# Four blocks of an eight-stage transformer kernel rewritten: layernorms, linear products, head normalisation and context sums

## The chip, the cores and the metric

The kernel runs on one core of a Trainium2 chip. Its time is device microseconds from start to end, and the median of several executions is compared. Each kernel is also executed once under the hardware profiler. The views shown come from that one execution, and its own time stands beside them.

## The reference

Four layers, each an attention and a feed-forward, both on the layernorm of x and added to x. There are 32 sequences of 100 tokens, 128 features, and a context of 1444 keys for each sequence. Cut to what the change touches:

```python
def layernorm(x, eps=1e-5): return (x - x.mean(-1)) / sqrt(x.var(-1) + eps)

# attention of layers 0 to 2: 16 heads of 8 features
q, k, v = heads(LN(x) @ Wq), heads(ctx @ Wk), heads(ctx @ Wv)
out = softmax(mask(q @ k.T / sqrt(8))) @ v        # [B, 16, 100, 8]
x = x + out @ Wo + bo
# (layer 2 is causal, so only the first 100 keys count)

# feed-forward of layer 1: three blocks
h = LN(x)
for blk in range(3):
    y = h @ dequant(2 * blk) + bias
    y = layernorm(y) * gamma[blk] + beta[blk]
    y = gelu(y)
    h = y @ dequant(2 * blk + 1) + bias + h
x = x + h

# attention of layer 3: y is LN(x); twice a linear attention, 8 heads of 16 features
def mhla(xq, xk, xv, W):
    Q, K, V = xq @ Wq, xk @ Wk, xv @ Wv           # [b, h, s, 16]
    A = softmax(K / 2, axis=-1).T @ V             # [b, h, 16, 16], sum over the keys
    return (softmax(Q / 2, axis=-1) @ A) @ Wo.T   # heads joined
y = ln(y + mhla(y, y, y, W1), g1, b1)
y = ln(y + mhla(y, ctx, ctx, W2), g2, b2)
y = ln(y + silu(y @ E1.T @ D1.T) @ E2.T @ D2.T, g3, b3)
x = x + y

# feed-forward of layer 3, 512 hidden features
h = gelu(LN(x) @ ternary(W_fc).T)
x = x + (layernorm(h) * ln_w + ln_b) @ ternary(W_proj).T
```

## The kernel before

x stays on the chip as `xT`, 128 features on the partitions and all 3200 tokens in the free dimension, in float32, with a second array `yT` of that shape. Most loops run over eight chunks of `CH` = 400 tokens, as 400 float32 columns fit one PSUM bank. The eight stages (attention 0, feed-forward 0, and so on) stand one behind the other. Within a stage each function opens a block, inside which every engine has its own instruction list and waits on semaphores. At the end of a block all engines meet. So the order of blocks is that of the calls, and nothing of a block starts before the last one has ended. There is no scheduler: the order on each engine is the order in which the code is written.

`layernorm` (lines 138 to 269) is called 15 times, once of them over four feature tiles at once (`tiles=4`, a layernorm over 512 features). For each chunk TensorE forms the mean by a product with a matrix of 1/128, which puts it on all partitions (`mu`, L167). VectorE subtracts it (`center`), ScalarE squares (`sq`), and TensorE sums the squares over the features. In that sum the squares are the stationary operand and one column of the means' matrix is moving (L175), so a chunk's variances come out as four columns of 100 partitions, one token each. ScalarE takes the square root, VectorE the reciprocal (`invert`), for four chunks at a time. To bring the result to all partitions, GpSimd (L230), for two chunks VectorE, writes four diagonal matrices of 100 x 100 per chunk (`diag`). A product with ones spreads them (`spread`, L186). VectorE then multiplies (`scale`), and ScalarE applies gain and bias where there are such (L220).

`linear` (L271 to L316) is called ten times. It loops four times over pairs of chunks. With one output tile (`mt` = 1) it uses two PSUM banks, and TensorE waits for the move out of a bank before it fills it again.

`normalize_heads` (L928) runs at the end of the attentions 0 to 2. The attention loop leaves unnormalised heads and their denominators in device memory (`sums`). The block loads the denominators as 128 partitions of 400 tokens, inverts them, stores them to device memory (`inv_dram`), and loads them back with each head's row broadcast to its eight partitions (`inv`). VectorE scales the heads, and TensorE forms the output product for each chunk.

`context_sums` (L1784) forms A for the context: 16 loop rounds of two sequences, each of 6 steps of 512 keys (`TG` = 4 tiles of 128 keys). In a step TensorE projects keys and values into one PSUM tile `kv` (four products of 256 columns, L1832). VectorE takes each head's maximum, subtracts it (L1870), ScalarE exponentiates, VectorE sums, inverts, and scales the values out of PSUM (L1887). TensorE then multiplies all 128 key features with all 128 value features (L1842), and `take` (L1893) keeps the diagonal blocks of 16 x 16. The tiles of keys and values have 3 buffers, so have the PSUM tiles. `project` for step k + 2 stands ahead of the sums of step k.

## Time and profile before

| what | value |
|---|---|
| three executions | 3838.55, 3850.44, 3833.4 us, median 3838.55 |
| profiled execution, its own time | 3833.08 us |
| its span | 3831.3 us, mean granted TensorE clock 0.863 |
| busy: PE, PEld | 2963.5 us (77%), 1922.5 us (50%) |
| busy: DVE, ACT, POOL | 2289.6 us (60%), 1584.1 us (41%), 286.4 us (7%) |
| DMA | 351.19 MB, mean 92 GB/s |

PE is TensorE's products, PEld its loads of stationary operands, which overlap with products. DVE is VectorE, ACT is ScalarE, POOL is GpSimd, SP the engine that issues most transfers. The span runs from the first to the last instruction. The granted clock is the share of TensorE's full clock that the chip gave it. A float32 product shows as two passes, each with its load.

The largest groups of instructions on the page belong to the attention loops of layers 0 and 1. Between and behind them stand the blocks of the change, so shares of the whole span say little about one of these blocks. They are read as stretches: a stretch is given by its two ends in microseconds from the start of the span. A row for a stretch has its ends and length, then the busy time of each engine in it with the number of its instructions, the granted clock, the busy share of the DMA engines and GB/s. In a timeline, neighbouring instructions of one kind are joined into one row, with their count behind an x. The idle time before it stands in brackets, with what ended it.

### The profile page before, as it was taken

The numbers are of one execution on the slowest core, as the hardware profiler recorded it, in microseconds if no ns is written. First come the engines' busy times: TensorE is split into PE (matmuls) and PEld (weight loads), VectorE is DVE, ScalarE is ACT, GpSimd is POOL, SyncE is SP. The second block draws the span as 40 slices with busy tenths as digits, with TensorE's granted clock in tenths as the row PEclk, the third lists the DMA queues.
The fourth block names the chain that finished last, engine by engine and source line by source line (L and its number), as shares of the span: only waits on it lengthen the run. The fifth ranks groups of instructions, "written<-read, shape, count | busy, mean of one in ns | idle before, by whom it ended". The sixth has DMA issues, their size and how long they took to land. (4 is left out here: it accounts for less than half of the span.)

```text
span 3831.3 us, 77799 instructions
## 1 busy us (share of the span) xinstructions
PE 2963.5 (77%) x32132; PEld 1922.5 (50%) x32132; DVE 2289.6 (60%) x4031; ACT 1584.1 (41%) x3335; POOL 286.4 (7%) x230
## 2 busy tenths in 40 slices
PE   5689995627856989999999985775375879998867
PEld 3356663314532555555556553333263457765445
DVE  3477774685436777878878772333543379975332
ACT  2355553314431555556656554242142222223332
POOL 2300000003440000000000000110200000011100
PEclk8899998858986999999989998786687589998887
DMA  3845552005987567566666571002442022200000
GB/s 121 264 88 102 100 100 66 7 0 226 417 332 104 92 95 104 96 98 104 100 94 104 89 105 45 8 0 95 71 86 66 1 81 82 80 17 1 1 6 18
DMA packets 232831, 351.19 MB, mean 92 GB/s; under 512 B 127867, under 2 KB 169807, under 8 KB 227723
## 3 DMA queue, kind: packets, MB, share of 16 engines
q1 hardware_dynamic: 229906, 331.72, 39.1%
q10 hardware_dynamic: 2592, 14.75, 0.9%
q8 instruction: 243, 3.98, 0.5%
q14 instruction: 90, 0.74, 0.1%
HBM read 222.71 MB, written 122.77 MB: 90 GB/s over the span
## 5 line engine op out<-in xcount | busy, mean ns | idle before, releaser
L865 ACT ACTIVATE probs<-score 128x400 f32<-128x400 f32 (+1 forms) x2048 | 889.5, 504 | 729.3 <-PE score L816 528.5
L889 DVE TENSOR_REDUCE row_max<-score 100x2 f32<-100x1024 f32 (+1 forms) x768 | 858.9, 1157 | 277.4 <-PE score L804 276.5
L804 PE MATMUL score<-k_pack,q_blk 97*100 97x512 bf16 (+1 forms) x2048 | 622.5, 392 | 140.2 <-DMA q_blk<-q_split 79.8
L816 PE MATMUL score<-q_blk,k_pack 103*128 103x200 bf16 (+1 forms) x4096 | 607.5, 256 | 48.7 <-DMA q_blk<-max_rows 37.6
L816 PEld LDWEIGHTS score<-q_blk,k_pack 103*128 103x128 bf16 (+1 forms) x4096 | 361.4, 100 | 317.0 <-ACT probs L865 59.0
L834 PE MATMUL acc<-probs,v_ext 128*9 128x100 f32 x16384 | 472.9, 256 | 30.6 <-issue 30.4
L834 PEld LDWEIGHTS acc<-probs,v_ext 128*9 128x9 f32 x16384 | 338.1, 92 | 136.5 <-issue 124.2
L804 PEld LDWEIGHTS score<-k_pack,q_blk 97*100 97x100 bf16 x2048 | 204.3, 129 | 292.0 <-issue 115.6
L893 DVE CUSTOM_DVE_ANT_0 score<-score,qm_bias 100x420 f32<-100x420 f32 x512 | 290.2, 625 | 99.1 <-PE score L804 98.7
L230 POOL TENSOR_TENSOR diag<-ident,rs 100x400 f32<-100x400 f32 x90 | 78.5, 899 | 2980.1 <-DVE rs L242 2979.4
L1832 PE MATMUL kv<-w2kv,ctx 128*128 128x256 f32 (+1 forms) x768 | 189.9, 387 | 5.7 <-DMA ctx<-in_ctxT 5.7
L540 PE MATMUL kb<-ctx,wk 128*128 128x420 f32 (+1 forms) x256 | 120.5, 594 | 66.9 <-DMA ctx<-in_ctxT 66.6
L820 PE MATMUL score<-ident_b,qm_bias 100*128 100x400 bf16 (+1 forms) x512 | 171.3, 335 | 0.0
L175 PEld LDWEIGHTS var<-mean,sq 128*100 128x100 f32 x1152 | 137.9, 190 | 52.0 <-issue 29.8
L1857 ACT ACTIVATE keys<-keys 128x512 f32<-128x512 f32 x96 | 60.4, 629 | 217.9 <-DVE keys L1870 217.9
L1832 PEld LDWEIGHTS kv<-w2kv,ctx 128*128 128x128 f32 (+1 forms) x768 | 132.1, 185 | 34.0 <-issue 10.6
L610 POOL TENSOR_TENSOR k_part<-k_rest,k_part 128x420 bf16<-128x420 f32 (+1 forms) x64 | 125.5, 1963 | 189.2 <-DVE k_part L584 189.2
L549 PEld LDWEIGHTS vb<-wv,ctx 128*128 128x128 f32 (+1 forms) x1024 | 120.2, 183 | 29.4 <-issue 20.5
L599 DVE SCALAR_TENSOR_TENSOR k_rest<-kb,bk,k_part 128x512 f32<-128x512 f32 (+1 forms) x96 | 63.5, 713 | 116.8 <-ACT k_part L564 116.5
L549 PE MATMUL vb<-wv,ctx 128*128 128x128 f32 (+1 forms) x1024 | 133.0, 277 | 0.0
L175 PE MATMUL var<-mean,sq 128*100 128x1 f32 x1152 | 128.3, 236 | 0.1
L1842 PE MATMUL acc<-vals,keys 128*128 128x128 f32 (+1 forms) x768 | 118.4, 293 | 8.0 <-DVE vals L1887 3.7
(304 smaller groups left out, 3667.8 us busy)
## 6 DMA issues: line engine op xcount, KB each, us to landing
k_pack<-k_split SPq DMA_DIRECT2D x192, 361.0 KB
v_ext<-v_ext SPq DMA_DIRECT2D x64, 864.0 KB, 10.0
ctx<-in_ctxT SPq DMA_DIRECT2D x64, 722.0 KB, 13.3
k_split<-k_part SPq DMA_DIRECT2D x32, 1083.0 KB, 13.0
k_pack<-k_split SPq DMA_DIRECT2D x192, 105.0 KB, 4.0
sums<-acc_sb SPq DMA_DIRECT2D x96, 200.0 KB, 3.2
v_ext<-v_ext SPq DMA_DIRECT2D x64, 288.0 KB, 4.2
k_split<-k_part SPq DMA_DIRECT2D x32, 315.0 KB, 4.3
```

The costliest lines, as they stand in the source:

```text
L175: ins = pe.matmul(var[i // G][0:S, col:col + 1], sq[i % NSQ][:, t, S * k:S * (k + 1)], mean[:, 0:1], start=t == 0, stop=t == tiles - 1)
L540: pe.matmul(kb[j % 4][:, 0:w], wk[:, :], ctx[n % 3][:, k * KC:k * KC + w], start=True, stop=True)\
L549: ins = pe.matmul(vb[j % 4][0:w, t * P:(t + 1) * P], ctx[n % 3][:, s:s + w], wv[:, :], start=True, stop=True)
L610: pool.tensor_tensor(parts[v][:, 2, :], rest[v][:, :], parts[v][:, 1, :], ALU.subtract).then_inc(k3_made, 1)
L804: ins = pe.matmul(banks[0:S, a, 0:w], q_blk[v][0:R_MASK + 1, p, a, :], k_pack[v][0:R_MASK + 1, p, k * KC:k * KC + w], start=True, stop=True)
L816: ins = pe.matmul(bank[0:w, 2 * S * pp:2 * S * (pp + 1)], k_pack[v][:, 2 * x + pp, t * KT:t * KT + w], q_blk[v][:, 2 * x + pp, :, :].rearr ...
L820: ins = pe.matmul(bank[0:w, 0:4 * S], qm_bias[:, t * KT:t * KT + w], ident_b[:, :, :].rearrange("q k c -> q (k c)"), start=False, stop=Tru ...
L834: ins = pe.matmul(acc[32 * g:32 * g + HD + 1, S * x:S * x + S], v_ext[v][0:w, t, 4 * x + g, :], probs[0:w, t % 2, x, g * S:(g + 1) * S], s ...
L865: act.activation(probs[0:w, t % 2, x, :], score2[unit % 3][0:w, 0:4 * S], ACT.Exp).then_inc(exps, 1)
L889: dve.tensor_reduce(row_max[:, :, p, k], banks[0:S, :, 0:w], AX.X, ALU.max).then_inc(score1_used, 1)
L893: ins = dve.tensor_tensor_reduce(s, s, qm_bias[:, k * KC:k * KC + w], 1.0, -3e38, ALU.add, ALU.max, row_max[:, a, p, k:k + 1])
L1832: ins = pe.matmul(kv[g][0:w, t, :, :], ctx[u][:, s:s + w], wkv[:, :], start=True, stop=True)
```

## The change

Four functions get other code, and three small arrays come from outside as constants.

- **layernorm.** The squares become the moving operand, a chunk in two halves of 200 tokens. The stationary operand `mean_rows` has 32 columns, of which one holds 1/128 and the rest are zero, so each product writes 32 partitions: the first half's sums in the first row of a group of 32, the second half's in the second. The four chunks of a half of the layernorm write the four groups of 32 partitions of one bank, two chunks in turn. Square root and reciprocal run on 128 partitions x 200 columns, for four chunks. The spread reads one of the two rows through a selector (`row_to_all`). GpSimd has no work in it any more. With `func`, gain, bias and the activation are one instruction. The feed-forward of layer 1 passes Gelu there, in place of three blocks with the activation alone.
- **linear.** No loop, and eight banks in turn.
- **normalize_heads.** The inverses stay where they are. Eight selector matrices (`pick_rows`, 512 KB) are loaded ahead of the heads, and TensorE spreads each chunk's inverses into PSUM with one product.
- **context_sums.** ScalarE copies the values out of PSUM (`raw`), GpSimd scales them. The sums multiply only blocks of 32 key features with the same 32 value features, as four products in four column groups. Buffers of keys and values are six, and `project` runs three steps ahead.

```diff
     def load_all(self, ctx):
...
+                sp.dma_start(self.mean_rows[:, :, :], d["mean_rows"]).then_inc(loaded, 16)
+                sp.dma_start(self.row_to_all[:, :, :], d["row_to_all"]).then_inc(loaded, 16)
...
     def layernorm(...)
-                def variances(i):
-                    pe.wait_ge(squared, i + 1)
-                    for k in range(K):
-                        for t in range(tiles):
-                            col = K * (i % G) + k
-                            ins = pe.matmul(var[i // G][0:S, col:col + 1], sq[i % NSQ][:, t, S * k:S * (k + 1)], mean[:, 0:1],
-                                            start=t == 0, stop=t == tiles - 1)
+                def variances(q):
+                    pe.wait_ge(squared, 2 * q + 2)
+                    for t in range(tiles):
+                        for u in range(2):
+                            for i in (2 * q, 2 * q + 1):
+                                ins = pe.matmul(var[i // HALF][group(i), 0:HC], mean_rows[:, u, :],
+                                                sq[i % NSQ][:, t, u * HC:(u + 1) * HC], start=u == 0 and t == 0,
+                                                stop=u == 1 and t == tiles - 1, skip_group_check=True)
                     ins.then_inc(var_ready, 1)
 
                 def spreads(i):
...
+                    pe.wait_ge(inverted, i // HALF + 1)
                     if i >= 3:
                         pe.wait_ge(scaled, i - 2)
-                    pe.matmul(spread_ps[i % 3][:, 0:CH], self.ones[0:S, :], diag[i % G][:, :, :].rearrange("q k s -> q (k s)"),
-                              start=True, stop=True).then_inc(spread, 1)
+                    for u in range(2):
+                        ins = pe.matmul(spread_ps[i % 3][:, u * HC:(u + 1) * HC], self.row_to_all[group(i), u, :],
+                                        rs[group(i), i // HALF, :], start=True, stop=True, skip_group_check=True)
+                    ins.then_inc(spread, 1)
 
                 for i in range(NC):
                     means(i)
-                    if i >= 2:
-                        variances(i - 2)
-                    if i == NC - 1:
-                        spreads(0)
...
+                    if i in (3, 5):
+                        variances((i - 3) // 2)
+                variances(2)
+                spreads(0)
+                spreads(1)
+                variances(3)
+                for i in range(2, NC):
                     spreads(i)
...
-                            act.activation(y, y, ACT.Identity, bias=beta[:, t:t + 1], scale=gamma[:, t:t + 1]).then_inc(shifted, 1)
+                            act.activation(y, y, func, bias=beta[:, t:t + 1], scale=gamma[:, t:t + 1]).then_inc(shifted, 1)
...
+                for i in range(HALF + 2):
                     center(i)
                 invert(0)
+                for i in range(HALF + 2, NC):
                     center(i)
                 scale(0)
+                scale(1)
                 invert(1)
...
     def normalize_heads(self, sums, wo, bo):
...
+                sp.dma_start(pick[:, :, :], self.d["pick_rows"]).then_inc(pick_in, 16)
                 for s in range(4):
                     sp.dma_start(yT[32 * s:32 * s + 32, :], groups[:, 0:HD, s, :]).then_inc(heads_in, 16)
-                sp.wait_ge(inverted, 1)
-                sp.dma_start(inv_dram.rearrange("h (k w) -> h k w", w=W), den[:, :]).then_inc(inv_out, 16)
-                sp.wait_ge(inv_out, 16)
-                for k in range(4):
-                    n = N // 4
-                    sp.dma_start(inv[:, k * n:(k + 1) * n], inv_dram[:, k * n:(k + 1) * n].unsqueeze(1).to_broadcast([H, HD, n]))\
-                        .then_inc(inv_in, 16)
...
+                def widen(k):
+                    if k >= 4:
+                        pe.wait_ge(scaled, k - 3)
+                    pe.matmul(wide[k % 4][:, 0:CH], pick[:, k, :], den[:, :], start=True, stop=True).then_inc(widened, 1)
...
-                self.layernorm(z, z, gamma=gamma[:, k:k + 1], beta=beta[:, k:k + 1])
-                self.on_scalar(z[:, :, :], z[:, :, :], ACT.Gelu)
+                self.layernorm(z, z, gamma=gamma[:, k:k + 1], beta=beta[:, k:k + 1], func=ACT.Gelu)
...
     def context_sums(...)
                     for t in range(TG):
                         w = keys_of(TG * g + t)
-                        ins = pe.matmul(acc[u][:, 0:P], keys[g][0:w, t, :, :].rearrange("q h e -> q (h e)"),
-                                        vals[g][0:w, t, :, :].rearrange("q h e -> q (h e)"),
-                                        start=g == 0 and t == 0, stop=g == G - 1 and t == TG - 1)
+                        for j in range(4):
+                            ins = pe.matmul(acc[u][32 * j:32 * j + 32, 0:32],
+                                            keys[k][0:w, t, 2 * j:2 * j + 2, :].rearrange("q h e -> q (h e)"),
+                                            vals[k][0:w, t, 2 * j:2 * j + 2, :].rearrange("q h e -> q (h e)"),
+                                            start=g == 0 and t == 0, stop=g == G - 1 and t == TG - 1, skip_group_check=True)
...
+                        act.activation(raw[k][:, :, :, :], heads(kv[k % G][0:KT, :, 1, :]), ACT.Copy).then_inc(copied, 1)
...
+                        pool.wait_ge(copied, K * i + (G + k + 1))
+                        pool.wait_ge(inverted, K * i + (k + 1))
+                        pool.tensor_tensor(vals[k][:, :, :, :], raw[k][:, :, :, :], wide(total[k]), ALU.mult).then_inc(vals_made, 1)
...
-                    dve.wait_ge(inverted, n)
-                    dve.tensor_tensor(vals[g][:, :, :, :], heads(kv[g][0:KT, :, 1, :]), wide(total[g]), ALU.mult).then_inc(vals_made, 1)
```

TensorE's list in the first layernorm, before. `mu` are the means, `var` the variances, `spread` the inverses on all partitions; the number behind x counts neighbouring instructions of one kind.

```order
L167 MATMUL mu_8<-xT,mean 128x400
L175 MATMUL var_10<-mean,sq 100x1 x4
L186 MATMUL spread_9<-diag,ones 128x400
L175 MATMUL var_10<-mean,sq 100x1 x4
L186 MATMUL spread_9<-diag,ones 128x400
L175 MATMUL var_10<-mean,sq 100x1 x4
L186 MATMUL spread_9<-diag,ones 128x400 x6
```

The same list of the change, from its first instruction to its last product.

```order
L170 MATMUL mu_9<-xT,mean 128x400 x4
L178 MATMUL var_11<-sq,mean_rows 32x200 x4
L170 MATMUL mu_9<-xT,mean 128x400 x2
L178 MATMUL var_11<-sq,mean_rows 32x200 x4
L170 MATMUL mu_9<-xT,mean 128x400 x2
L178 MATMUL var_11<-sq,mean_rows 32x200 x4
L188 MATMUL spread_10<-rs,row_to_all 128x200 x4
L178 MATMUL var_11<-sq,mean_rows 32x200 x4
L188 MATMUL spread_10<-rs,row_to_all 128x200 x12
```

Before, three spreads stood among the last variances. Now all eight spreads stand behind the third pair of chunks, two of them ahead of the last pair's variances and six behind it.

TensorE's list in a piece of a round of the context sums, before. `kv` are the projections of a step, `acc` the sums over the keys, REGISTER_ALU computes the values that a wait compares with.

```order
L1832 MATMUL kv_799<-w2kv,ctx_787 128x256 x4
L1839 REGISTER_ALU
L1842 MATMUL acc_800<-vals_793,keys_790 128x128 x4
L1832 MATMUL kv_799<-w2kv,ctx_787 128x256 x3
L1832 MATMUL kv_799<-w2kv,ctx_787 36x256
L1839 REGISTER_ALU
L1842 MATMUL acc_800<-vals_791,keys_788 128x128 x4
```

The same place of the change.

```order
L1803 REGISTER_ALU
L1807 MATMUL kv_773<-w2kv,ctx_742 128x256 x4
L1816 REGISTER_ALU
L1820 MATMUL acc_774<-vals_759,keys_747 32x32 x16
L1803 REGISTER_ALU
L1807 MATMUL kv_773<-w2kv,ctx_742 128x256 x4
L1820 MATMUL acc_774<-vals_760,keys_748 32x32 x16
```

Each step's four products of 128 x 128 have become 16 of 32 x 32, behind the same four projections.

SP's list in the first head normalisation, before. `den` are the denominators, `yT` the heads, the first `inv` is the array in device memory.

```order
L947 DMA den<-sums 32x1x400 x4
L949 DMA yT<-sums 32x1x3200 x4
L951 DMA inv<-den 128x400
L955 DMA inv<-inv 128x1x800 x4
```

The same place of the change.

```order
L919 DMA den<-sums 32x1x400 x4
L920 DMA pick<-in_pick_rows 128x1024
L922 DMA yT<-sums 32x1x3200 x4
```

The store and the four loads behind it are gone, and one load stands between the denominators and the heads.

## Rows read from the trace of the kernel before

**Rows 1.** Head of the profile page: the whole span.
```profile
span 3831.3 us, 77799 instructions
```

**Rows 2.** Layernorm stretches: length; busy us (count) PE, PEld, DVE, ACT, POOL; clock; DMA.
```profile
696.80:716.90 20.10, 19.07 (x96) 11.97 (x96) 10.45 (x20) 6.11 (x12) 5.29 (x6) 0.92 0.00 1
...
2458.90:2478.80 19.90, 17.81 (x96) 11.24 (x96) 10.48 (x20) 10.07 (x20) 5.29 (x6) 1.00 0.00 1
...
2605.00:2637.30 32.30, 31.37 (x96) 20.78 (x96) 10.83 (x20) 6.10 (x12) 5.12 (x6) 0.53 0.00 1
...
3501.10:3522.90 21.80, 19.77 (x96) 12.29 (x96) 10.46 (x20) 11.33 (x20) 5.29 (x6) 0.90 0.00 1
...
3717.60:3798.30 80.70, 68.30 (x336) 48.17 (x336) 30.15 (x20) 33.78 (x44) 5.00 (x6) 0.71 0.00 1
...
2478.80:2483.30 4.50, 0.00 (x0) 0.00 (x0) 0.00 (x0) 4.15 (x2) 0.00 (x0) 0.81 0.01 2
```

**Rows 3.** Linear products, one head normalisation, the context sums; same columns.
```profile
2450.40:2458.90 8.50, 6.42 (x16) 2.47 (x16) 0.00 (x0) 4.72 (x8) 0.00 (x0) 1.00 0.00 0
...
2483.20:2502.20 19.00, 14.87 (x32) 5.88 (x32) 5.07 (x8) 4.78 (x9) 0.00 (x0) 0.86 0.00 0
...
2570.60:2581.60 11.00, 9.10 (x16) 3.70 (x16) 5.07 (x8) 0.02 (x1) 0.00 (x0) 0.70 0.00 0
...
3601.80:3623.30 21.50, 12.85 (x32) 5.17 (x32) 4.57 (x8) 8.72 (x12) 0.00 (x0) 1.00 0.00 1
...
629.20:672.00 42.80, 8.94 (x16) 3.17 (x16) 11.50 (x17) 0.00 (x0) 0.00 (x0) 0.57 0.27 87
...
3085.30:3389.50 304.20, 291.57 (x1536) 223.12 (x1536) 275.46 (x517) 80.95 (x112) 0.00 (x0) 0.98 0.24 78
```

**Rows 4.** Layernorm timelines: start, us, engine, line, what, count [idle before].
```profile
701.16 0.92 PE L167 MATMUL mu<-xT,mean 128*128 128x400 f32 x2
...
701.91 0.79 PE L175 MATMUL var<-mean,sq 128*100 128x1 f32 x8
...
3719.66 6.54 PE L167 MATMUL mu<-h,mean 128*128 128x400 f32 x19
...
3778.62 19.66 ACT L220 ACTIVATE h<-h,bias,gain 128x400 f32<-128x400 f32 x32
```

**Rows 5.** Column groups in the attention loop: ns min/median/max, then the timeline.
```profile
L834 PE MATMUL acc<-probs,v_ext x16384: 246/249/374, 206.9 to 2361.5; 128*9 128x100 f32 x174, 36*9 36x100 f32 x26
...
1801.96 0.87 PE L834 MATMUL acc<-probs,v_ext 128*9 128x100 f32 x32
...
1802.76 0.64 PE L804 MATMUL score<-k_pack,q_blk 97*100 97x512 bf16 x2
```

**Rows 6.** Reciprocals of the head normalisations: count, then ns min/median/max.
```profile
L966 DVE RECIPROCAL den<-den x3: 2652/2653/2654, 634.3 to 2918.2; 128x400 f32<-128x400 f32 x3
```

**Rows 7.** Timeline of VectorE in one step of the context sums.
```profile
3122.03 0.69 DVE L1864 TENSOR_REDUCE top<-kv 128x32 f32<-128x512 f32 x1 [0.16 <-PE kv L1832]
...
3123.83 0.34 DVE L1883 RECIPROCAL total<-total 128x32 f32<-128x32 f32 x1
```

**Rows 8.** First head normalisation: timeline, then GB/s in forty slices of 626:666.
```profile
651.85 2.50 SPq L955 DMA_DIRECT2D inv<-inv  x4
...
660.84 1.06 DVE L971 TENSOR_TENSOR yT<-yT,inv 128x400 f32<-128x400 f32 x2 [23.91 <-DMA inv<-inv]
...
GB/s 0 146 59 0 10 67 64 90 51 90 102 152 206 115 102 128 102 115 102 102 102 102 102 109 21 11 0 214 272 259 243 275 259 112 3 0 0 0 0 0
```

**Rows 9.** DMA issues in the context sums: count, KB each, us to landing.
```profile
ctx<-in_ctxT SPq DMA_DIRECT2D x32, 722.0 KB, 4.1
```

**Rows 10.** Context sums, 3100 to 3380, by line: count, busy, ns, idle.
```profile
L1864 DVE TENSOR_REDUCE top<-kv 128x32 f32<-128x512 f32 x92 | 63.7, 692 | 18.7 <-PE kv L1832 18.7
```

**Rows 11.** GpSimd scaling by heads in the linear attention: ns min/median/max.
```profile
L2067 POOL TENSOR_TENSOR qk<-qk,inv x32: 620/622/626, 3415.9 to 3550.3; 100x256 f32<-100x256 f32 x32
```

**Rows 12.** Output products of the linear attention; columns as in rows 2.
```profile
3486.00:3500.00 14.00, 13.04 (x76) 5.64 (x68) 2.96 (x6) 0.00 (x0) 0.00 (x0) 0.50 0.00 0
```

More of the change, by code:

```diff
@@ L159, in chunk, with group @@
                 return a[:, :, i * CH:(i + 1) * CH]
+            def group(i):
+                return slice(32 * (i % HALF), 32 * (i % HALF) + 32)
             @block.tensor
@@ L189, in _ @@
+                    ins.then_inc(spread, 1)
                 for i in range(NC):
                     means(i)
-                    if i >= 2:
-                        variances(i - 2)
-                    if i == NC - 1:
-                        spreads(0)
-                for i in range(NC - 2, NC):
-                    variances(i)
-                    spreads(i - NC + 3)
-                for i in range(3, NC):
+                    if i in (3, 5):
+                        variances((i - 3) // 2)
@@ L202, in _ @@
             def _(act):
-                act.activation(first[:, :], self.eps[0:S, 0:1], ACT.Sqrt)
+                act.activation(first[:, :], self.eps[:, 0:1], ACT.Sqrt)
                 for i in range(NC):
@@ L306, in _ @@
                 def _(act):
-                    takes(act, lambda y, x, m, i, u: act.activation(
-                        y, x, func, bias=0.0 if bias is None else bias[:, m:m + 1]))
+                    for n in range(NC * mt):
+                        i, m = divmod(n, mt)
+                        act.wait_ge(product, n + 1)
+                        act.activation(chunk(dst, i)[:, m, :], ps[n % 8][:, 0:CH], func, bias=0.0 if bias is None else bias[:, m:m + 1])\
+                            .then_inc(moved, 1)
             else:
@@ L311, in _ @@
                 def _(dve):
-                    def put(y, x, m, i, u):
-                        a = add[:, m, bass.ds(i * (2 * CH) + u * CH, CH)]
+                    for n in range(NC * mt):
+                        i, m = divmod(n, mt)
+                        y, x, a = chunk(dst, i)[:, m, :], ps[n % 8][:, 0:CH], chunk(add, i)[:, m, :]
+                        dve.wait_ge(product, n + 1)
                         if bias is None:
-                            return dve.tensor_tensor(y, a, x, ALU.add)
-                        return dve.scalar_tensor_tensor(y, x, bias[:, m:m + 1], a, ALU.add, ALU.add)
-                    takes(dve, put)
+                            dve.tensor_tensor(y, a, x, ALU.add).then_inc(moved, 1)
+                        else:
+                            dve.scalar_tensor_tensor(y, x, bias[:, m:m + 1], a, ALU.add, ALU.add).then_inc(moved, 1)
     def loads(self, pairs):
@@ L1856, in _ @@
                         act.wait_ge(lowered, K * i + (k + 1))
-                        act.activation(keys[k % G][:, :, :, :], keys[k % G][:, :, :, :], ACT.Exp, scale=0.5).then_inc(exped, 1)
+                        act.activation(keys[k][:, :, :, :], keys[k][:, :, :, :], ACT.Exp, scale=0.5).then_inc(exped, 1)
+                        act.activation(raw[k][:, :, :, :], heads(kv[k % G][0:KT, :, 1, :]), ACT.Copy).then_inc(copied, 1)
+            @block.gpsimd
+            def _(pool):
+                with pool.Fori(0, B // 2) as i:
+                    for k in range(K):
+                        pool.wait_ge(copied, K * i + (G + k + 1))
+                        pool.wait_ge(inverted, K * i + (k + 1))
+                        pool.tensor_tensor(vals[k][:, :, :, :], raw[k][:, :, :, :], wide(total[k]), ALU.mult).then_inc(vals_made, 1)
             @block.vector
@@ L2195, in ffn3 @@
             self.linear(y3, w[0], h, func=ACT.Gelu)
-            self.layernorm(h, h, tiles=F, mean=mean4, gamma=gain, beta=bias)
+            self.layernorm(h, h, tiles=F, mean=(mean4, mean_rows4), gamma=gain, beta=bias)
             self.linear(h, w[1], x3, add=x3)
```

182 lines of the change are left out of this document (77 added, 105 removed).

## The prediction

> **What bounds the kernel now.** The program runs stage after stage with all engines meeting between two blocks, so I did not begin with shares of the span [rows 1] but cut the span into the blocks that the change touches and asked for the busy time of each engine in each [rows 2, 3]. A block's length can then be read by itself, and a gain in one is a gain in the whole, as nothing of the next block runs beside it. The reader is to see which engine fills a block. In a warm layernorm TensorE is busy 19.1 of 20.1 us. In a linear product of 8.5 us TensorE has 6.4. In a head normalisation of 42.8 us no engine is busy for more than 11.5: it waits for transfers. In the context sums TensorE has 291.6 of 304.2 us, and VectorE 275.5. The timelines inside the blocks came next, because they show what a block repeats. The touched blocks are 15 layernorms, 3 activations that stand alone (4.5 each), 8 linear calls in 5 stretches, 3 head normalisations and the context sums. Two more linear calls, in the last feed-forward, are 32 dense products each; I take nothing from them. The attention loops, most of the span, are not touched.
>
> **Layernorms.** TensorE streams 19 passes of 400 columns in 6.54 us, 0.34 us each, and a product is two passes, so 0.67 us, or 0.84 ns per column and pass [rows 4]. A chunk's variances are eight passes of one column behind loads of 100 columns: 0.79 us, 0.10 each; mean and variance of one chunk end up 1.40 us apart. The change makes the squares the moving operand: for each pair of chunks four products of 200 columns, eight passes of 0.17 us. The two chunks of a pair write different column groups. That such groups share the array is in the attention loop: 32 passes in 0.87 us, of which the last has 0.25, so they start 0.02 us apart, and four start in 0.08 us, which one stream of 100 columns lasts by itself (100 x 0.84 ns) [rows 5]. Two at a time gives 4 x 0.17 = 0.68 us per pair. After the last pass 0.80 - 0.62 - 0.08 = 0.10 us go by until the full array starts: the price of a change of grouping. A pair costs 0.88 us, four of them 3.5 us, where the variances cost about 6.
>
> The Trainium skill has a rule that speaks against this ("TensorEngine Tiling (Array Packing)", Tiling Modes): changing the tiling mode, not only the tile, drains TensorE. If a drain were the whole record of the pass before (0.25 us), each change would cost 0.15 us more than the row's 0.10, some 1.2 us per layernorm and 0.4 us per step of the context sums, together near 56 us. The sum goes by the row's 0.10.
>
> In exchange VectorE inverts 200 columns over all partitions, twice. 400 columns take 2.65 us [rows 6] and 32 take 0.34 [rows 7], so 200 take 0.34 + 168 x 6.3 ns = 1.40 us. This is the critical addition, as nothing can be spread until it is done. The way through a warm block: 6 means (4.0) and two pairs (1.76), drain and square root (0.6), reciprocal (1.40), handovers (0.3): 8.0 us. Then two centrings that queued behind the reciprocal (1.2), the last square (0.65), the last pair (0.9), drain and root (0.65), second reciprocal (1.4), handover (0.1): 12.9. Then four spreads at 0.67 and the last scaling (0.8): 16.4, with the 0.3 between blocks 16.7. Where gamma follows, one more activation, 17.3. GpSimd's diagonals leave the path altogether.
>
> Six plain warm ones (20.1 to 20.7, sum 122.2) save 22.0. Three with gamma in the last attention (21.8, 21.4, 22.2) save 13.5. Three in the second feed-forward (19.9, 20.6, 19.8) take in the Gelu and save its blocks (3 x 4.5): 60.3 + 13.5 - 51.9 = 21.9. The table for Gelu loads while ScalarE would wait for the second reciprocal; without that cover it costs about 1 us each ((8.72 - 4.72) / 4 by ScalarE's busy time with four loads and with none [rows 3]). Two (31.9 and 32.3) ran at half clock throughout, the second with a granted clock of 0.53 [rows 2]. All of TensorE's work at that level makes 29.5; a rise at the first variances makes 18.9. The rows don't show which a new block gets; I take 21, nearer the lower end, as the work is that of the warm ones, whose granted clock was 0.92 to 1.00. That saves 22.2. The one with four tiles (80.7): means 21.4, three pairs at 2.9, two spreads 1.35, the last pair, drain and root end at 35; then ScalarE's 32 affine steps, which took 19.7 us in one run [rows 4], make 54.7. With 2 for a spell at the lower clock, which had 0.71 there, I take 57. It saves 23.7. Sum: 103.3.
>
> **Linear products.** Eight banks and no loop: 8 x 0.67 plus load, drain, last move and the 0.3 between blocks is 6.5 us [rows 3]. In the second feed-forward a first product (8.5), two stretches of an adding product and the next first one (19.0 and its like of 19.2) and a last (11.0) make 57.7 for six calls; now 39.0. The adding ones started at half clock (0.70 in the last) after the Gelu alone had left TensorE idle. Silu and the product behind it go from 21.5 to 13.9, one table load instead of four (6.5 + 0.9 + 6.5). Saved: 18.7 + 7.6 = 26.3. Bounds: two calls at half clock cost 3 us more each.
>
> **Head normalisations.** Gone are the store of the inverses and four broadcast loads: the loads go out at 651.85, and the scaling starts at 660.84 after an idle of 23.9 us [rows 8]. But the heads themselves are on the way until about 651: the rate holds at 102 to 109 GB/s up to the 24th slice (of one us) and then falls to 21 and 11. So the wait does not go, it ends with the heads, and the 512 KB of selectors are queued ahead of them. 722 KB land in 4.1 us [rows 9], so 512 KB add up to 2.9; I take 653, two thirds of that, as part of it overlaps. Behind it TensorE has 5 remaining selector products beside the 8 that it had; at 0.67 they fit the block's rhythm, while the cold start costs about 1 us more. Saved: 660.84 - 653.0 - 1.0 = 6.8, three times 20.4. Bounds 4.9 to 9.8 each.
>
> **Context sums.** 92 steps in 280 us, 3.04 each, and VectorE still waits for TensorE's projections (18.7 us) [rows 10]; 12 us lie around the 96 steps. Removed from VectorE is the scaling of the values, a fifth of its work: its starts are 0.6 us apart [rows 7], so the rest is 2.1. It goes to GpSimd, where 256 elements of the same kind take 0.62 us [rows 11], 512 about 1.2; that hides in a step, also at twice its price. TensorE's step: projection 8 x 256 x 0.84 ns = 1.72, 0.06 for the short tile, changes of grouping 0.27, and 32 passes of 32 columns in eight fours. Nothing here shows such a four. By its stream it lasts 0.03 us; if its four loads go one after another at the 0.10 us for 100 columns [rows 4], 0.13. I take 0.05, nearer the lower end, because four loads (of 9 columns) hide in 0.08 in [rows 5]. Sum 2.45, with handovers 2.5: 96 x 2.5 + 12 = 252, saved 52 (bounds 64 and nothing). ScalarE has two passes of 0.6 in 2.5, so the added copy is covered. What is late next is TensorE itself.
>
> **Sum.** 103.3 + 26.3 + 20.4 + 52 = 202. The two added loads at the start (some 0.8 us) and fewer semaphores to clear cancel. The profiled execution took 3833.1 us (span 3831.3), 0.14% under the median of 3838.55. 3833.1 - 202 = **3631 us**. A measurement of this kernel can tell about 0.5%, 19 us, from no change.
>
> **Rivals.** *The clock falls in the layernorms' tails.* The spreads use 32 of 128 rows. In the output products of the linear attention, which use 16 rows per group, TensorE is busy for 13.0 of 14 us and the granted clock is 0.50 [rows 12], the level of 1.2 GHz. If so here, four spreads double (2.7 us) and the next block starts cold (1.3): 12 x 4 = 48 us, 3679. The old warm layernorm kept 0.92 with half its time in one-column passes, which speaks against it. Chance 0.17. The Trainium skill says ("TensorE: Matmul & The Clock Gate", Part 1) that the throttled state is the default and activity releases it; by that rule an emptier array is a risk, and [rows 12] agree.
>
> *The loads of 32 columns go in single file.* Fours of 0.13: a step of 1.72 + 0.06 + 0.27 + 1.02 = 3.07, the context sums take 307, and 55 us are lost: 3686. For it: [rows 4], where a short pass costs its load. Against it: [rows 5]. Chance 0.14.
>
> *The selectors hold the heads back.* At the heads' own 102 GB/s the 512 KB add 5 us: 14 us lost, 3645. Chance 0.08.
>
> *Slower: the groups of the context sums don't share the array.* 32 passes one after another at the 0.10 us of [rows 4]: 3.2 us, a step of 5.25, 516 us. That is 212 more than before against 150 saved elsewhere: 3895. It decides from 0.086 us per pass, where the stage takes 473. Against it stand [rows 5]. Chance 0.03.
>
> **How the numbers follow.** 0.58 for the forecast, whose own range is 3599 to 3660 by the bounds above. With the rivals at 3645, 3679 and 3686 and some of both, 3590 to 3710 holds 8 in 10. Faster by over 0.5%: 0.96; within: 0.01; slower: 0.03.
>
> **What would show it.** Layernorms of 16 to 17.5 us whose longest idle time on TensorE ends with a reciprocal of 1.4 us; passes of 200 columns starting in twos; the idle time before the head scaling about 16 us, ended by the heads' transfer or a selector product behind it; a context step near 2.5 us with TensorE full and GpSimd at 1.2; clock 1.00 in the spreads. I am wrong if short fours cost over 0.08, if the clock falls, or if GpSimd's products take over 2.5 us.

## The result and the profile after

The changed kernel takes 3650.24 us (median of four, 3646.8 to 3652.22) beside 3835.98 us of the kernel before: ratio 0.9541, 95% interval 0.9498 to 0.9584. The forecast was 3631, its own range 3599 to 3660, with 8 chances in 10 for 3590 to 3710. The profiled execution took 3646.8 us, its span is 3644.9 where [rows 1] has 3831.3: 186.4 us less, where 202 were forecast.

Blocks still stand one behind the other, so the gain can be read block by block, each from its start to the start of the next:

| term | forecast saving | measured saving (us) |
|---|---|---|
| six plain warm layernorms | 22.0 | 13.1 |
| three with gain and bias | 13.5 | 8.0 |
| three with Gelu | 21.9 | 22.1 |
| two that were cold | 22.2 | 30.0 |
| the one with four tiles | 23.7 | 25.6 |
| eight linear products | 26.3 | 12.7 |
| three head normalisations | 20.4 | 18.1 |
| context sums | 52 | 61.8 |
| sum | 202 | 191.4 |
| all blocks not touched | 0 | -5.1 |

The total came out near the forecast partly by luck, because misses of both signs met: 28 us are missing in the plain layernorms, those with gain and the linear products, and 18 us came on top in the cold layernorms and the context sums. The last line sums differences of both signs in code that the change leaves alone: 10.1 us less in the attention loops of layers 0 and 1, 2.1 more in that of layer 2, 5.8 more in the linear attention, and 7.3 more in the rest.

These are stretches of the changed kernel, with the columns of [rows 2, 3], whose rows they answer to: the plain warm layernorm, the first one of the second feed-forward, the first linear product there, an adding one with the next, the two around Silu, the layernorm with four tiles, one head normalisation, the context sums.

```profile
679.40:695.00 15.60, 13.65 (x80) 7.82 (x80) 11.16 (x18) 6.46 (x12) 0.00 (x0) 0.99 0.00 0
2390.60:2409.70 19.10, 17.07 (x80) 9.82 (x80) 11.20 (x18) 6.46 (x12) 0.00 (x0) 0.77 0.00 1
2409.90:2418.80 8.90, 8.10 (x16) 4.13 (x16) 0.00 (x0) 4.74 (x8) 0.00 (x0) 0.71 0.00 0
2436.40:2452.30 15.90, 14.11 (x32) 7.30 (x32) 5.07 (x8) 4.75 (x8) 0.00 (x0) 0.81 0.00 1
3451.30:3466.40 15.10, 13.56 (x32) 7.01 (x32) 4.57 (x8) 5.31 (x9) 0.00 (x0) 0.84 0.00 1
3557.40:3612.80 55.40, 41.23 (x224) 24.42 (x224) 31.26 (x18) 34.08 (x44) 0.00 (x0) 0.85 0.00 1
623.10:655.00 31.90, 15.91 (x32) 7.63 (x32) 11.55 (x17) 0.00 (x0) 0.00 (x0) 0.68 0.15 63
2994.30:3236.50 242.20, 233.07 (x3840) 168.42 (x3840) 213.60 (x421) 127.53 (x208) 101.59 (x96) 0.98 0.29 98
```

Read the granted clock first. Two layernorms with the same 80 passes take 15.6 and 19.1 us, at 0.99 and 0.77. The linear product behind the second one has 0.71, where the old one had 1.00 [rows 3] and took 8.0 us from block to block; it now takes 9.0, although its loop is gone. The slower layernorm loses time at both ends. It starts at the lower level, and its first eight passes take 4.83 us where those of the other take 2.92 (the columns of [rows 4]):

```profile
679.49 2.92 PE L170 MATMUL mu<-xT,mean 128*128 128x400 f32 x8 [0.62 <-PEq L1015]
```

```profile
2390.70 4.83 PE L170 MATMUL mu<-xT,mean 128*128 128x400 f32 x8 [0.62 <-PEq L1015]
```

And the clock falls at its end:

```profile
2402.11 0.87 PE L178 MATMUL var<-sq,mean_rows 128*32 128x200 f32 x8 [0.21 <-ACT sq L210]
...
2402.91 0.95 PE L188 MATMUL spread<-rs,row_to_all 32*128 32x200 f32 x8
...
2403.48 1.40 DVE L232 RECIPROCAL rs<-sd 128x200 f32<-128x200 f32 x1 [0.51 <-ACT sd L214]
...
2404.94 4.12 PE L188 MATMUL spread<-rs,row_to_all 32*128 32x200 f32 x16 [1.08 <-DVE rs L232]
```

The same 16 passes take 2.61 us where the clock stays up, as in the first layernorm of the stretches:

```profile
691.83 2.61 PE L188 MATMUL spread<-rs,row_to_all 32*128 32x200 f32 x16 [1.08 <-DVE rs L232]
```

So of the 3.4 us between the two layernorms, 1.9 are lost ahead of these passes, which start 12.4 and 14.3 us behind the layernorm's first instruction, and 1.5 in them.

The longest idle time on TensorE, 1.08 us, ends with the reciprocal of 1.40, as forecast. In it or behind it the clock falls to its lower level: by the records of the granted clock once in each of the 15 layernorms, 12 to 17 us from its start (38 in the one with four tiles), and the block behind starts at that level.

A step of the context sums now runs at TensorE's pace, as its timeline shows:

```profile
3123.56 1.06 POOL L1845 TENSOR_TENSOR vals<-raw,total 128x512 f32<-128x512 f32 x1 [1.38 <-DVE total L1870]
...
3124.24 1.99 PE L1807 MATMUL kv<-w2kv,ctx 128*128 128x256 f32 x8
...
3126.17 0.46 PE L1820 MATMUL acc<-vals,keys 128*32 128x32 f32 x32
...
3126.55 0.70 PE L1807 MATMUL kv<-w2kv,ctx 128*128 128x256 f32 x2
```

The durations of its short products, in the columns of [rows 5]:

```profile
L1820 PE MATMUL acc<-vals,keys x3072: 192/196/263, 3007.5 to 3235.8; 128*32 128x32 f32 x192
```

From one step's first projection to the next, 2.31 us go by (3124.24 to 3126.55), with the steps that wait 2.40 on average, (242.1 - 12) / 96. The 32 short passes have 0.46 us, of which the last has 0.196, so eight fours take 0.26 up to there: a four takes 0.03.

In the first head normalisation VectorE's scaling waits 15.6 us, and the releaser is now the transfer of the heads:

```profile
641.40 1.05 DVE L937 TENSOR_TENSOR yT<-yT,wide 128x400 f32<-128x400 f32 x2 [15.61 <-DMA yT<-sums]
```

### The profile page after: what moved, and what is told of

Same layout as the page of the kernel before. It is cut to its first block and busy times, and to the rows that moved or that the text cites. A ratio compares the mean times of both kernels' runs of the same rounds, so it can differ in the third digit from the quotient of the medians.

```text
span 3644.9 us, 81319 instructions
## 1 busy us (share of the span) xinstructions
PE 2822.6 (77%) x34148; PEld 1802.9 (49%) x34148; DVE 2235.1 (61%) x3906; ACT 1618.2 (44%) x3422; POOL 308.8 (8%) x236
## 5 line engine op out<-in xcount | busy, mean ns | idle before, releaser
L1845 POOL TENSOR_TENSOR vals<-raw,total 128x512 f32<-128x512 f32 x96 | 101.6, 1058 | 512.4 <-DVE total L1870 512.4
L1456 POOL MEMSET q_blk<- 103x12800 bf16 x1 | 10.8, 10770 | 1479.3 <-POOLq L1379 1479.3
L205 ACT ACT_TABLE_LOAD x13 | 16.7, 1283 | 223.2 <-PEq L93 119.8
L1560 PE MATMUL score<-causal_b,ident_b 100*100 100x400 bf16 x128 | 48.8, 382 | 80.3 <-DMA q_blk<-q_split 79.4
## 6 DMA issues: line engine op xcount, KB each, us to landing
v_ext<-v_ext SPq DMA_DIRECT2D x64, 864.0 KB, 10.1
```

The lines of the kernel that those rows point to most:

```text
L1845: pool.tensor_tensor(vals[k][:, :, :, :], raw[k][:, :, :, :], wide(total[k]), ALU.mult).then_inc(vals_made, 1)
```

## The experiments

Why did the clock fall? Two theories stood against each other: **theory 1**, TensorE's idle time before the last reciprocal; **theory 2**, the spreads, which use 32 of the array's 128 rows. All kernels but one are the changed kernel with one edit.

**Spreads on all rows.**

```diff
-    ins = pe.matmul(spread_ps[...], self.row_to_all[group(i), u, :], rs[group(i), i // HALF, :], ...)
+    r = 32 * (i % HALF) + u
+    ins = pe.matmul(spread_ps[...], self.ident[:, r:r + 1].to_broadcast([P, P]), rs[:, i // HALF, :], ...)
```

> The changed kernel, but each spread product reads all 128 rows of the inverses through one identity column repeated over 128 columns, instead of 32 rows through a selector. Theory 1 (TensorE's idle 1.08 us before the last six spreads lets the clock fall): the wait is still there, so the clock still falls in it; plain layernorms that end in the fall stay at 19.0 us or rise by the 0.4 us that two spreads no longer share, linear products of eight chunks stay at 8.5 to 8.8, total about 3652 us. Theory 2 (products that use 32 of 128 rows let it fall): no fall in the spreads; layernorms of 15.6 (warm at their start) to 17.3 us (cold), plus 0.4; linear products near 6.5; total about 3615 us.

**A dense filler, and a sparse one**, between the last variances and the third spread. (The texts below speak of the last six spreads; the wait of 1.08 us stands before the last four. The third and fourth need only the first reciprocal, so the filler pushes them into that wait.)

```diff
                 variances(3)
+                pe.wait_ge(centered, NC)
+                for u in range(2):     # dense
+                    pe.matmul(mu[u][:, 0:300], self.ident[:, :], self.xT[:, 0:300], start=True, stop=True)
+                for u in range(3):     # or sparse
+                    pe.matmul(mu[u][:, 0:HC], self.row_to_all[0:32, 0, :], rs[0:32, 0, :], start=True, stop=True)
```

> The changed kernel with two added products of 128 rows, 128 columns and 300 moving columns (1.0 us) in each layernorm, between the last variances and the last six spreads, whose output nothing reads. Both theories: TensorE no longer idles there and it is dense work, so the clock should stay at 1.00: layernorms of 15.6 to 17.3 us, linear products near 6.5, total about 3615 us. If the clock still falls in the spreads with no idle ahead of them, theory 1 (the idle time) is wrong.

> The same place filled with three products of 32 rows and 200 moving columns (1.0 us), output unread. Theory 1 (idle time): as with dense work, no fall, total about 3615 us. Theory 2 (32 of 128 rows in use): the fall stays, layernorms of 19 us, linear products of 8.5 to 8.8, total about 3650 us.

The second feed-forward as a stretch, from its first layernorm to its last linear product (four layernorms, six linear products): first the changed kernel,

```profile
2390.60:2511.30 120.70, 103.85 (x416) 57.75 (x416) 60.28 (x96) 57.82 (x98) 0.00 (x0) 0.83 0.00 1
```

then, with its first linear product ahead, the kernel with spreads on all rows,

```profile
2426.60:2433.10 6.50, 5.61 (x16) 2.96 (x16) 0.00 (x0) 4.75 (x8) 0.00 (x0) 1.00 0.00 0
2408.10:2521.30 113.20, 98.44 (x416) 57.76 (x416) 61.07 (x96) 57.64 (x98) 0.00 (x0) 0.97 0.00 1
```

the one with the dense filler,

```profile
2427.20:2436.80 9.60, 8.56 (x16) 4.30 (x16) 0.00 (x0) 4.75 (x8) 0.00 (x0) 0.68 0.00 0
2409.90:2528.90 119.00, 104.40 (x432) 57.00 (x432) 60.24 (x96) 57.68 (x98) 0.00 (x0) 0.89 0.00 1
```

and the one with the sparse filler:

```profile
2424.70:2433.00 8.30, 7.33 (x16) 3.74 (x16) 0.00 (x0) 4.75 (x8) 0.00 (x0) 0.78 0.00 0
2405.20:2525.30 120.10, 103.97 (x440) 57.87 (x440) 60.46 (x96) 57.64 (x98) 0.00 (x0) 0.85 0.00 1
```

With the dense filler TensorE no longer waits for the second reciprocal. This is its timeline in the layernorm ahead of that linear product:

```profile
2420.97 0.87 PE L178 MATMUL var<-sq,mean_rows 128*32 128x200 f32 x8 [0.21 <-ACT sq L213]
2421.77 1.28 PE L202 MATMUL mu<-xT,ident 128*128 128x300 f32 x4
2422.98 3.56 PE L188 MATMUL spread<-rs,row_to_all 32*128 32x200 f32 x24
2427.47 1.00 PE L273 MATMUL lin<-yT,wt 128*128 128x400 f32 x1 [0.93 <-PEq L147]
```

One row follows on the other, and yet the linear product starts at the lower level: its first pass takes 1.00 us with its end, where the kernel with spreads on all rows has 0.57:

```profile
2420.84 1.62 PE L189 MATMUL spread<-rs,ident 128*128 128x200 f32 x8
2422.88 2.97 PE L189 MATMUL spread<-rs,ident 128*128 128x200 f32 x16 [0.42 <-DVE rs L233]
2426.78 0.57 PE L271 MATMUL lin<-yT,wt 128*128 128x400 f32 x1 [0.93 <-PEq L147]
```

Over the whole kernel the clock falls in 14 of the 15 layernorms with the dense filler, in 10 before their last instruction and in 4 within 0.5 us behind it, and in 14 with the sparse one (13 and 1). So the idle time alone does not bring the falls: theory 1 is not enough, and my expectation of the dense filler was wrong with it. The dense filler did put the falls later, to the last 2 us of most layernorms, and the 15 layernorms together took 302.0 us, where two profiles of the changed kernel have 308.5 and 312.0.

With spreads on all rows a wait of 0.42 us is left, and the gap between blocks. The clock then falls inside two layernorms, in neither of them in the spreads (in one 1.1 us from its start, in the one with four tiles 2 us behind the last spread), 2.7 to 3.5 us behind the end of three, and in one linear product. Theory 2 fits: what TensorE ran ahead of the falls was products of 32 rows, and with the same values spread by products of 128 rows no fall is left in the spreads. But this edit also ends the sharing of the array by two spreads (eight passes last 1.62 us in place of 0.95), so it is not shown whether the empty rows or the sharing counts. The variances, which write 32 of 128 columns, stay as they were, so they alone don't bring it.

All linear products together take 99.2 us in place of 111.8. The layernorms take 311.4 where the two profiles of the changed kernel have 308.5 and 312.0, so they gain nothing: most of the plain ones still start at the lower level. The totals hardly show any of this: 3648.78, 3643.2 and 3642.02 us, ratios 0.9501 (0.9447 to 0.9556), 0.9491 (0.943 to 0.9551) and 0.9481 (0.9429 to 0.9534). By its total the kernel with spreads on all rows would speak for theory 1 (3652 expected, against 3615). But the second attention loop alone took 1238 us in its profile and 1216 in that of the changed kernel, with the same code, so the blocks decide.

The Trainium skill ("TensorE: Matmul & The Clock Gate", Part 1) says that the clock is granted by how busy TensorE has been lately. Busy time as the profile counts it did not decide here: with the dense filler the rows run on without a break from 2420.97 to 2426.54, and the clock falls at 2426.61. With spreads on all rows the same place, with 0.42 us of idle time, has no fall. The measurement decides. (The shares over the whole stretch, 104.4 of 119.0 us at 0.89 and 98.4 of 113.2 at 0.97, can't tell, as the same products count as busy for longer at the lower level.)

**The old layernorm, all else changed** (with its Gelu apart).

> The changed kernel with the layernorm of before (and its three activations that stand alone); linear products, head normalisation and context sums stay changed. Theory (the unrolled linear products lost their gain only because the new layernorm hands them a low clock): the first linear product of a block takes 6.5 us where the old looped one took 7.7; the adding ones still start behind a lone activation, at half clock, near 8.8. Rival (an unrolled linear block runs at the low clock whatever comes ahead of it): 8.8 for both. Total about 3650 + 99 = 3749 us, a few us less by the theory.

Its first linear product, as a stretch:

```profile
2428.40:2435.00 6.60, 5.61 (x16) 2.96 (x16) 0.00 (x0) 4.74 (x8) 0.00 (x0) 1.00 0.00 0
```

6.3 us from first to last instruction where the loop took 7.7: the forecast of 6.5 holds for a linear product that gets the full clock. So the rival, a low clock whatever comes ahead, is refuted. An adding one, started behind a lone Gelu, took 9.0. Total 3742.43 us (four executions, 3732.75 to 3789.2), ratio 0.9791 (0.9709 to 0.9873).

**The context sums in halves.** Full products behind the new path of the values; then column groups with the values scaled by VectorE.

```diff
...
-    for j in range(4):
-        ins = pe.matmul(acc[u][32 * j:32 * j + 32, 0:32], keys[k][0:w, t, 2 * j:2 * j + 2, :]..., vals[k][...]...)
+    ins = pe.matmul(acc[u][:, 0:P], keys[k][0:w, t, :, :]..., vals[k][0:w, t, :, :]...)
...
```

> The changed kernel with the sums of the context as full products of 128 x 128 again, behind the same path of the values over ScalarE and GpSimd and the same six buffers. Theory (TensorE bounds the step, and the column groups shorten it): eight passes of 128 columns take 0.86 us in place of 0.46 plus two changes of grouping, so a step is 1.72 + 0.06 + 0.86 + handover = 2.7 us, the stage 96 x 2.7 + 12 = 271 us against 242. Rival (the relief of VectorE gave the whole gain): 242 us.

```diff
-    act.activation(raw[k][:, :, :, :], heads(kv[k % G][0:KT, :, 1, :]), ACT.Copy).then_inc(copied, 1)
-    pool.tensor_tensor(vals[k][:, :, :, :], raw[k][:, :, :, :], wide(total[k]), ALU.mult).then_inc(vals_made, 1)
+    dve.tensor_tensor(vals[k][:, :, :, :], heads(kv[k % G][0:KT, :, 1, :]), wide(total[k]), ALU.mult).then_inc(vals_made, 1)
...
```

> The changed kernel with the values scaled out of PSUM by VectorE again, no copy and no GpSimd; column groups and six buffers of keys and values stay. Theory (both halves of the edit are needed): VectorE has five operations again, 4 x 0.6 + 0.34 = 2.75 us in a step, so it becomes the bound: 96 x 2.75 + 12 = 276 us against 242. Rival (TensorE's shorter sums gave the whole gain): 242 us.

The whole stage of the first, then of the second:

```profile
2985.05:3267.40 282.35, 276.59 (x1536) 227.66 (x1536) 213.75 (x421) 127.64 (x208) 101.75 (x96) 0.99 0.27 84
```

```profile
3015.33:3291.95 276.62, 238.58 (x3840) 168.42 (x3840) 268.35 (x517) 81.07 (x112) 0.00 (x0) 0.98 0.27 86
```

In the first TensorE is busy for 276.6 of 282.4 us and VectorE for 213.8, in the second VectorE for 268.4 of 276.6 and TensorE for 238.6. Each half alone saves 22 or 27 us of the old 303.9, both together 62: whichever is left out is the next bound. The first was 11 us above its forecast of 271, the second met its 276. Totals 3679.75 (0.9674, 0.9599 to 0.975) and 3685.87 us (0.9691, 0.9601 to 0.978).

**Heads by columns, and selectors from the identity.**

```diff
-    for s in range(4):
-        sp.dma_start(yT[32 * s:32 * s + 32, :], groups[:, 0:HD, s, :]).then_inc(heads_in, 16)
+    w = N // 4
+    for j in range(4):
+        for s in range(4):
+            sp.dma_start(yT[32 * s:32 * s + 32, j * w:(j + 1) * w], groups[:, 0:HD, s, j * w:(j + 1) * w]).then_inc(heads_in[j], 16)
...
     for k in range(NC):
+        if k % (NC // 4) == 0:
+            dve.wait_ge(heads_in[k // (NC // 4)], 64)
```

> The changed kernel with the heads loaded in four pieces of 800 columns, each with its own semaphore, so that VectorE scales a chunk once its piece is there. Theory (the wait left in the block is for the heads' transfer): the work of six of eight chunks goes beside the transfer; from the reciprocal to the end the block takes about 22 us in place of 31.8, three times, so some 28 us less in all. Rival (16 transfers of a quarter each, issued one after another at 0.65 us and with rows of 3200 bytes, move the bytes more slowly): 30 us or more.

```diff
-    sp.dma_start(pick[:, :, :], self.d["pick_rows"]).then_inc(pick_in, 16)
+    rows = self.ident[:, :].rearrange("q (h k) -> q k h", k=NC).unsqueeze(3).to_broadcast([P, NC, H, HD])
+    dve.tensor_copy(pick[:, :, :].rearrange("q k (h e) -> q k h e", e=HD), rows).then_inc(pick_made, 1)
```

> The changed kernel without the load of 512 KB of selectors: VectorE writes them from the identity matrix while it would wait for the denominators. Theory (the selectors delay the heads by about 2 us): from the reciprocal to the end 29.5 to 30 us in place of 31.8, 31.4 and 30.3. Rival (the transfer of the selectors was hidden beside that of the heads): 31.5 us.

VectorE in the first head normalisation, heads by columns:

```profile
625.57 2.65 DVE L936 RECIPROCAL den<-den 128x400 f32<-128x400 f32 x1 [24.48 <-DMA den<-sums]
...
631.95 1.05 DVE L942 TENSOR_TENSOR yT<-yT,wide 128x400 f32<-128x400 f32 x2 [3.73 <-DMA yT<-sums]
...
643.78 0.57 DVE L942 TENSOR_TENSOR yT<-yT,wide 128x400 f32<-128x400 f32 x1 [1.71 <-DMA yT<-sums]
```

and its first scaling with selectors from the identity:

```profile
637.78 1.05 DVE L938 TENSOR_TENSOR yT<-yT,wide 128x400 f32<-128x400 f32 x2 [14.22 <-DMA yT<-sums]
```

With the heads in pieces the first scaling waits 3.73 us in place of 15.61. From the reciprocal to the end the three blocks take 21.5, 22.4 and 20.7 us (31.8, 31.4 and 30.3): the theory's 22. The transfer itself stays at 102 to 110 GB/s with rows of 12,800 or 3,200 bytes. Without the load of the selectors the wait is 14.22 us. From the reciprocal to the end the three blocks take 29.8, 28.8 and 29.2 us, the theory's 29.5 to 30 or a little less. But the third reciprocal starts 0.8 us later: from the end of the attention loop to the end of the block the edit saves 2.0, 2.9 and 0.3 us, so it paid in two of three. Totals 3625.01 (0.9531, 0.9461 to 0.9601) and 3631.98 us (0.9549, 0.9455 to 0.9643); two runs each, so the block says more than the total.

**Together**, and two attempts at the layernorm's tail, beside the changed kernel on the same chip.

> The changed kernel with three edits together: spreads that read all 128 rows, heads loaded in four pieces, selectors written from the identity. By the single runs: linear products 12.6 us less, layernorms 2.8 more, head normalisations 3 x 9.6 less, the selectors' place in the queue 2 us each less where the pieces don't hide it. Sum about 40 us less than the changed kernel beside it. Rival (the gains are given back, as blocks behind start at a lower clock or the attention loops move): within 15 us of the changed kernel.

> The combined kernel with the last pair's variances ahead of the second spread, not behind it. Theory (a spread of 0.67 us on all rows delays the last root by about 0.4 us): each layernorm 0.3 to 0.4 us shorter, 5 us in all, clock as in the combined kernel. Rival (the last squares are late anyway): no difference.

> The kernel with the earlier variances, but the first two of the last six spreads through selectors of 32 rows, which share the array. If few products of 32 rows don't lower the clock: layernorms 0.4 us shorter, linear products stay at 6.3 and 12.9 us. If they do (theory 2 with a small dose): linear products between 6.3 and 8.8 us, and the total 5 us or more above the kernel without them.

> The changed kernel itself once more, beside the three above on the same chip, for their totals. About 3650 us, 0.954 of before; layernorms, linear products, head normalisations and context sums as in its first profile within 2 us, but with the falls of the clock at other places.

The combined kernel takes 3596.58 us, ratio 0.9402 (0.9361 to 0.9442). The changed kernel beside it takes 3650.83, ratio 0.955 (0.951 to 0.9589): 54 us less where about 40 were expected, and the intervals don't touch. Of the 62 us between their profiles, 14 lie in the linear products (97.3 against 111.3 us) and 35 between the attention loops' ends and those of the head normalisations (27.8, 28.5 and 29.0 us against 40.7, 39.6 and 39.6). Another 12 lie in the attention loops of layers 0 and 1, which no edit touched. The layernorms have 311.7 and 312.0. The second profile of the changed kernel repeats the first in linear products, head normalisations and context sums, but its layernorms take 3.4 us more, not within the 2 us that I expected.

Earlier variances bring nothing: 17.6 us per layernorm of the second feed-forward as before, 317.1 over all 15 in place of 311.7, total 3606.3 us, 0.9429 (0.9388 to 0.9471). The rival's reason, squares that come late, is not what the trace shows. In the second layernorm of that feed-forward the second root does come 0.39 us earlier, 10.45 us from the start. But VectorE's list has the second scaling ahead of the second reciprocal, and that scaling now waits for the spread that went behind the variances:

```profile
2413.65 0.57 DVE L238 TENSOR_TENSOR z<-z,spread 128x400 f32<-128x400 f32 x1 [1.40 <-PE spread L189]
2414.14 1.40 DVE L233 RECIPROCAL rs<-sd 128x200 f32<-128x200 f32 x1
```

So the reciprocal starts 11.81 us from the layernorm's start, in the combined kernel 11.30.

Two spreads on 32 rows among eight don't lower the clock there (linear products at 6.3 and 12.9 us) and don't shorten the layernorm (17.6 us): 3612.66 us, 0.9441 (0.9402 to 0.9481), not clear of the kernel without them.

## Why the prediction held, and where it failed

- **Clock 1.00 in the spreads: wrong.** This is a step that failed. I gave the rival of falling clocks 0.17 and argued from the old layernorm, which kept 0.92 with half its time in one-column passes. Those passes load operands of 128 rows; the new spreads use 32, and the products of [rows 12], with 16 rows per group, were the nearest row. The price falls on the blocks behind: 13.6 us are missing in the eight linear products, of which spreads on all rows give back 9.7 and the combined kernel 11.4. In the layernorms the last four spreads take 2.61 us at the full clock and up to 4.12 where it falls, 5.1 us more over the six plain ones.
- **"Warm" layernorms: wrong, and the larger miss in them.** I took blocks with the 0.92 of [rows 2] for warm and priced a way at the full clock. All six plain ones of the kernel before start at the lower level, like this one in its first 3 us:

```profile
2429.98:2432.98 3.00, 2.96 (x5) 1.67 (x6) 0.57 (x1) 2.02 (x3) 0.00 (x0) 0.50 0.02 5
```

  So do five of the six in the changed kernel, and two of the three with gain. My way through the block had no term for it. The last four spreads start 13.8 to 15.4 us from the layernorm's start, against 12.4 where the start is warm: 10.6 us in the five, 5.2 in the two. That a warm one came out 0.8 us shorter than forecast takes some of it back, so that 14.4 us are missing in the nine. The edits that keep the clock up in the spreads don't touch this.
- **Linear products at 6.5 us: right in the work, wrong in the clock.** 6.3 us behind a layernorm that leaves the clock up, 8.5 to 8.8 in the changed kernel.
- **The way through a warm layernorm:** 15.6 and 0.3 between blocks where the clock held, 16.7 forecast. The last four spreads start 12.4 us from the start, 12.9 forecast, and they take 2.61, 2.68 forecast. The third and fourth, which I had left out of the path, go side by side in different groups of 32 rows: 0.95 us for eight passes, within the wait for the second reciprocal.
- **Change of grouping, 0.10 us: right.** The last variances start at 2402.11, the spreads at 2402.91, 0.80 later, of which four pairs of passes take 4 x 0.17. That leaves 0.12, not the 0.25 by which I had read the drain rule of the Trainium skill ("TensorEngine Tiling (Array Packing)", Tiling Modes).
- **Cold layernorms: 17.3 and 17.2 us from first to last instruction, 21 with the gap forecast.** The clock rose within the means, 3.5 and 3.4 us from the start, earlier than my lower bound assumed.
- **Context sums: mechanism right, size off.** Fours at 0.03 us, not 0.05, and a step of 2.40, not 2.5, give 61.8 us saved against 52. GpSimd needs 1.06 us (1.2 forecast) and hides. Single file for loads, rival two, is refuted by the row of 0.46 us.
- **Head normalisations: right in the wait, mis-sized behind it.** The wait ended with the heads 26.4 us behind the loop, as forecast (653.0 less 626.2 is 26.8). From the first scaling to the end the block takes 13.5 us, 11.1 before, so my 1.0 for a cold start was 2.4. And it is not the clock, which has nearly the same mean in both, before and after:

```profile
660.84:671.95 11.11, 8.94 (x16) 3.17 (x16) 8.84 (x16) 0.00 (x0) 0.00 (x0) 0.78 0.01 1
```

```profile
641.40:654.91 13.51, 11.80 (x26) 5.79 (x26) 8.90 (x16) 0.00 (x0) 0.00 (x0) 0.80 0.00 0
```

  TensorE has ten more passes, the five selector products that I had let fit the block's rhythm, and is busy for 2.9 us more. No run takes them out alone, but they are the likely price.

Open: whether the empty rows or the sharing of the array by two products lets the clock fall, and what in the blocks ahead leaves it low at the start of most plain layernorms. The attention loops also differ by up to 35 us between profiles of kernels that all leave them alone (1206 to 1242 us for the second). I have not tried what does that.

## What to carry to other kernels

A small product that spares TensorE time can cost more in the blocks behind it than it saves, as these did on 32 of the array's rows: read the granted clock of the next block, and try the same product on all rows with a selector of zeros and one. Read the clock at a block's start too, before calling it warm: a mean of 0.92 over the block hid 3 us at half clock. When two engines are both near the bound of a step, halves of an edit look poor alone; judge them together. A wait for a whole transfer may be made a wait for its first piece.

## What the hardware showed unexpectedly

- The clock fell in or right behind products of 32 rows although TensorE had no wait ahead of them (at 14 of 15 layernorms with the dense filler, in no layernorm's spreads when these use all rows).
- Two products in different groups of 32 rows run side by side: eight passes of 200 columns in 0.95 us, while eight on all rows take 1.62.
- One column of the identity, repeated 128 times by a step of zero, serves as stationary operand; its load takes 190 ns, that of the 32-row selector 185.
- The heads' transfer stays near 102 to 110 GB/s whether it is asked for in 4 or in 16 pieces, while slices of about 1 us reach 218 to 336 GB/s, by where they are cut, with the 512 KB of selectors ahead of it. Without them none goes over 122 from the loads of the denominators on.
